# Causal mask moved from a TensorE product into VectorE's running-maximum pass, in a fused attention and low-rank-expert kernel

## The diff under test

The product with the mask table is left out of the score group. In the 256 diagonal units VectorE makes one instruction of the mask and the maximum: it adds the mask (bf16, in SBUF) to the scores, multiplies by -1, writes the negated scores back into PSUM, and takes the minimum over them and the running value. This takes the place of the reduction, and where there was an earlier unit also of the drain and the small minimum. The exponent reads those units with scale -1. The mask table grows to 128x1024 and is loaded before attention, not at the start. The other 384 units are as before.

```diff
-    C_MV = din("c_mv", (128, 512), BF16)
+    C_MV = din("c_mv", (128, 1024), BF16)
...
+        maskb = pview(poolf, "maskb", 1024, BF16, 28672)
...
                              krdup[64 * j:64 * j + 64, kb * 512:(kb + 1) * 512], start=False, stop=(kb != qt))
-            for j, kb in enumerate(kbs):
-                if kb == qt:
-                    m = e.matmul(pair(par)[:, j * 512:(j + 1) * 512], idb[:], mV[:], start=False, stop=True)
             m.then_inc(pe_sc, 1)
...
+            e.wait_ge(ld_mask, 16)
             for tick in range(plan.n + LAG + 2):
...
                     e.wait_ge(pe_sc, i + 1)
-                    if g == 0:
+                    if qt in blocks(qt, g):
+                        e.tensor_tensor_reduce(src, src, maskb[:, 1024 - 512 * len(blocks(qt, g)):1024], -1.0,
+                                               nm[(i - 2) % 8] if g > 0 else 3.0e38, ALU.add, ALU.min,
+                                               nm[i % 8]).then_inc(v_mx, 1)
+                    elif g == 0:
                         e.reduce_max(nm[i % 8], src, AX, negate=True).then_inc(v_mx, 1)
                     else:
                         e.reduce_max(nmg[i % 4], src, AX, negate=True)
...
-                    e.activation(probs[i % NPR][:, 0:wid], pair(i % 2)[:, 0:wid], ACT.Exp,
-                                 bias=nm[i % 8]).then_inc(s_exp, 1)
+                    e.activation(probs[i % NPR][:, 0:wid], pair(i % 2)[:, 0:wid], ACT.Exp, bias=nm[i % 8],
+                                 scale=-1.0 if qt in blocks(qt, g) else 1.0).then_inc(s_exp, 1)
...
-            e.dma_start(out=mV[:], in_=C_MV[:]).then_inc(ld_const, 16)
...
+            e.dma_start(out=maskb[:], in_=C_MV[:]).then_inc(ld_mask, 16)
             for p in range(2):
                 for k in range(8):
                     sp_load_pair(e, p, k)
```

More of the change, by code:

```diff
@@ L221, in build_nc @@
         pe_rg, s_rg = sem("pe_rg"), sem("s_rg")
-        ld_wk, ld_q, v_one = sems("ld_wk", 2), sems("ld_q", 2), sem("v_one")
+        ld_wk, ld_q, v_one, ld_mask = sems("ld_wk", 2), sems("ld_q", 2), sem("v_one"), sem("ld_mask")
         pe_ax, s_ax = sem("pe_ax"), sem("s_ax")
@@ L239, in build_nc @@
         idf = sbuf("idf", (128, 128), F32)
-        mV = sbuf("mV", (128, 512), BF16)
         stats = sbuf("stats", (128, 64), F32)
@@ L540, in pe_scores @@
                              qrp[p % 2][64 * j:64 * j + 64, (h % 2) * 1024 + qt * 128:(h % 2) * 1024 + (qt + 1) * 128],
-                             krdup[64 * j:64 * j + 64, kb * 512:(kb + 1) * 512], start=False, stop=(kb != qt))
-            for j, kb in enumerate(kbs):
-                if kb == qt:
-                    m = e.matmul(pair(par)[:, j * 512:(j + 1) * 512], idb[:], mV[:], start=False, stop=True)
+                             krdup[64 * j:64 * j + 64, kb * 512:(kb + 1) * 512], start=False, stop=True)
             m.then_inc(pe_sc, 1)
@@ L653, in dve_own @@
         def dve_own(e):
-            e.wait_ge(ld_const, 48)
+            e.wait_ge(ld_const, 32)
             for c in range(10):
@@ L1201, in _ @@
                 sp_output(e)
+    mybir.codegen_inst_isa_subclasses(nc)
     return nc
@@ L1281 @@
                                for d in range(8) for j in order])
-        mv = np.zeros((128, 512), dtype=np.float32)
+        mv = np.zeros((128, 1024), dtype=np.float32)
         jj = np.arange(128)[:, None]
-        mv[:, 0:128][np.arange(128)[None, :] > jj] = NEG_BIG
+        mv[:, 512:640][np.arange(128)[None, :] > jj] = NEG_BIG
         for k in range(1, 4):
             if order[k] > g:
-                mv[:, k * 128:(k + 1) * 128] = NEG_BIG
+                mv[:, 512 + k * 128:512 + (k + 1) * 128] = NEG_BIG
         def own_table(t):
```

## The program it belongs to

```python
def attention(xn, ...):                      # 2 sequences of 4096, D 4096, 32 heads
    c_q = xn @ w_q_down
    q_nope, q_rope = heads(c_q @ w_q_up_nope), rope(heads(c_q @ w_q_up_rope))
    c_kv, k_rope = xn @ w_kv_down, rope(xn @ w_k_rope)
    q_lat = einsum('bhsd,hdr->bhsr', q_nope, w_uk)
    scores = (einsum('bhsr,btr->bhst', q_lat, c_kv) + einsum('bhsd,btd->bhst', q_rope, k_rope)) / sqrt(192)
    scores = where(causal, scores, finfo.min)
    out_lat = einsum('bhst,btr->bhsr', softmax(scores), c_kv)
    return heads_to_cols(einsum('bhsr,hdr->bhsd', out_lat, w_uv)) @ w_out

def low_rank(xn, A, B, Wr):                  # 64 experts of rank 16, 16 of them gated
    G = softmax_of_top16(xn @ Wr.T)
    return einsum('nkr,kdr->nd', einsum('nd,krd->nkr', xn, A) * G[:, :, None], B) * 2.0

xn = layernorm(x)
return x + attention(xn, ...) + low_rank(xn, ...)
```

## Where the time went without the edit

| what | number |
|---|---|
| profiled execution / its span on core 2 | 2957.49 us / 2955.9 us |
| TensorE, VectorE, ScalarE busy over the span | 94%, 48%, 48% |
| in 1500 to 1900 us: TensorE, VectorE, ScalarE busy | 389.72, 302.34, 310.42 us of 400 |
| clock granted to TensorE in 1500 to 1900 us | 1.00 |
| in 2200 to 2400 us: TensorE busy, clock | 163.26 us of 200, 0.90 |
| chain that ended last: TensorE, mask product (L544) | 85%, 2.1% of the span |
| mask product (L544) in 1100 to 2200 us | 204 times, 390 ns in the record |
| exponent (L937) of a two-block unit, same stretch | 421 times, 1116 ns |

### Its profile

The page is one execution under the profiler, slowest core; times in us unless marked ns, Lnnn a source line. Parts: engine busy times, 40 slices in busy tenths (PEclk is TensorE's granted clock), DMA queues, the critical chain, the costliest instruction groups (busy, mean ns, idle before and its releaser), DMA issues.

```text
span 2955.9 us, 54696 instructions; the slowest of 8 cores (2921.9 to 2955.9 us)
## 1 busy us (share of the span) xinstructions
PE 2781.3 (94%) x18586; PEld 1458.3 (49%) x18928; DVE 1414.3 (48%) x2729; ACT 1410.7 (48%) x2167; POOL 225.9 (8%) x392
## 2 busy tenths in 40 slices
PE   2799998999999999999999999999999689999999
PEld 2444444555555555555555555555555334444444
DVE  5311004554444277777777777777777620000100
ACT  6200003545556477777777777777777510000000
POOL 0000000000000001111111111111110110000000
PEclk7799999889999999999999999999999889999999
DMA  9265424467664167887777788777677986766663
GB/s 266 48 111 104 89 58 125 131 135 192 181 174 157 45 113 144 152 148 135 134 137 146 143 140 145 143 136 134 133 142 139 162 188 139 140 136 146 144 144 93
DMA packets 700972, 404.16 MB, mean 137 GB/s; under 512 B 620256, under 2 KB 640992, under 8 KB 687008
## 3 DMA queue, kind: packets, MB, share of 16 engines
q1 hardware_dynamic: 681696, 305.22, 46.4%
q0 software_dynamic: 19008, 95.43, 19.8%
HBM read 304.84 MB, written 39.85 MB: 117 GB/s over the span
## 4 chain that ended last, share of the span: by engine, by line
PE 85%; ACT 5%; DMA 4%; issue 2%; SPq 2%; DVE 1%; ACTq 1%; DVEq 0%; POOL 0%; POOLq 0%
PE ps L595 15%; PE ps L381 15%; PE ps L517 8%; PE ps L461 7%; PE ps L511 7%; PE ps L535 7%; PE ps L574 7%; PE ps L539 6%; PE ps L600 4%; DMA probsT<-probs 3%; PE ps L481 3%; PE ps L544 2%; ACT probs L937 2%; PE ps L462 1%; PE ps L449 1%
## 5 line engine op out<-in xcount | busy, mean ns | idle before, releaser
L937 ACT ACTIVATE probs<-ps,stats 128x1024 bf16<-128x1024 f32 (+1 forms) x640 | 659.2, 1030 | 131.9 <-DVE stats L789 75.7
L787 DVE TENSOR_REDUCE stats<-ps 128x1 f32<-128x1024 f32 (+1 forms) x384 | 419.1, 1091 | 133.0 <-PE ps L544 85.6
L595 PE MATMUL ps<-woutb,attn_cat 128*128 128x512 bf16 x2001 | 450.1, 380 | 2.9 <-issue 0.4
L574 PE MATMUL ps<-vtm,probsT 128*128 128x130 bf16 x4608 | 372.7, 221 | 32.6 <-DMA probsT<-probs 31.4
L574 PEld LDWEIGHTS ps<-vtm,probsT 128*128 128x128 bf16 x4608 | 316.2, 98 | 120.3 <-issue 47.9
L785 DVE TENSOR_REDUCE stats<-ps 128x1 f32<-128x1024 f32 (+1 forms) x256 | 296.4, 1158 | 116.4 <-PE ps L539 81.2
L535 PE MATMUL ps<-kfm,qnp 128*128 128x512 bf16 x985 | 316.4, 382 | 28.4 <-ACT probs L937 15.7
L595 PEld LDWEIGHTS ps<-woutb,attn_cat 128*128 128x128 bf16 x2048 | 200.7, 98 | 242.9 <-issue 2.4
L381 PE MATMUL ps<-xnfmB,wbuf 128*128 128x512 bf16 (+1 forms) x1318 | 292.3, 381 | 2.8 <-DVE xnfmB L665 1.3
L812 DVE TENSOR_TENSOR outb<-ps,xdb 128x512 f32<-128x512 f32 x64 | 44.3, 692 | 512.4 <-PE ps L600 432.6
L517 PE MATMUL ps<-wuvb,ckvfm 128*128 128x256 bf16 x2048 | 266.3, 274 | 0.0
(11 more groups left out here) (116 smaller groups left out, 2719.2 us busy)
## 6 DMA issues: line engine op xcount, KB each, us to landing
xbuf_b<-xkv SPq DMA_DIRECT2D x48, 1024.0 KB, 9.9
woutb<-wout POOLq DMA_DIRECT2D x15, 2048.0 KB, 17.2
xbuf_a<-xkv SPq DMA_DIRECT2D x16, 1024.0 KB, 15.1
xdb<-xkv SPq DMA_DIRECT2D x64, 256.0 KB, 5.6
out_own<-outb SPq DMA_DIRECT2D x64, 256.0 KB, 4.6
wbuf<-wqd POOLq DMA_DIRECT2D x12, 1024.0 KB, 10.2
wqnb<-wqn POOLq DMA_DIRECT2D x32, 384.0 KB, 6.2
probsT<-probs SPq DMA_TRANSPOSE x640, 2.9
```

The source lines that it names most:

```text
L574: m = e.matmul(bank(4 + i % 2)[:, 0:130], probsT[i % NPT][:, k * 128:(k + 1) * 128], v4[h // 2 % 2][:, 8 * g + k, h % 2, :], start=(k == 0 ...
L595: e.matmul(bank(tt), attn3[:, fc, tt * 128:(tt + 1) * 128], w3[:, k, :], start=(half == 0 and k == 0), stop=False)
L787: e.reduce_max(nmg[i % 4], src, AX, negate=True)
L937: e.activation(probs[i % NPR][:, 0:wid], pair(i % 2)[:, 0:wid], ACT.Exp, bias=nm[i % 8]).then_inc(s_exp, 1)
```

## Forecast, written ahead of the run

TensorE was taken to set the pace in attention, busy 389.72 of 400 us. Gains of 28 us (two-block ticks) and 24 us (one-block ticks), 52 less 4 for ScalarE, gave 2910 us, between 2892 and 2948 us.

## On the chip

Run time went down by 0.78%.

The changed kernel took 2936.54 us (median) beside 2958.11 us for the kernel before, a ratio of 0.9922 with a 95% interval of 0.9902 to 0.9943: faster by 0.8%, about 22 us, less than half of what was forecast. The profiled execution of the changed kernel was its fastest (2928.58 us), so differences in the profiles are some us larger than that.

A forecast was written before the change was run, and what follows sets the result against it.

The forecast's parts named there:

- 28 us in two-block diagonal ticks: Attention, first fifteen pairs: 120 two-block ticks limited by TensorE each save the mask product's 0.23 us, 28 us in all.
- 24 in one-block diagonal ticks: Attention: 120 one-block ticks wait in turn for VectorE and ScalarE; shorter latency saves an estimated 0.2 us each, 24 us.
- 4 for ScalarE: Attention ticks: exponent, eviction and correction take about 2.0 us of ScalarE, so 4 us of the 52 may be lost.
- the price of a mask product: Attention ticks with equal other work: 2.41 us with a mask product, 2.18 without, so one product costs 0.23 us.
- in the 120 two-block ticks of the first fifteen pairs TensorE is the limit: Attention: TensorE sets the pace in all these ticks, so removing each mask product saves 0.23 us, 28 us together.
- 0.2 us in each of 120 one-block diagonal ticks, 24 us: Attention: product, and in three of four the small minimum with drain, leave the latency shared by two bank pairs.
- The fused pass holds nothing up: VectorE, masked ticks: fused pass at a plain pass's pace, about 1.8 us of VectorE per tick; at half pace, about 3010 us.
- The last pair, for which nothing was counted: Last pair of heads in attention: it waits for transposes and weights, so no gain was counted.

## Review

### Why the prediction was wrong in size

The forecast was 48 us less, as the sum of 28 us in two-block diagonal ticks and 24 in one-block diagonal ticks, less 4 for ScalarE. The kernel became 0.8% faster, 22 us in the median and 26.5 us of attention in the profiles. The direction was right, and so was the price of a mask product in a tick where TensorE sets the pace; that TensorE sets the pace in all two-block ticks was wrong, and the gain in one-block ticks was put too high. (A two-block tick handles two blocks of 512 keys, a one-block tick one; a pair of heads has 40 ticks, numbered from 0 as the pairs are.)

**Main cause: part of the gain was given back as waits for transposes that were held up by loads.** With the weight loads of later head pairs and the load of the low-rank operand taken out of the attention ticks of both kernels, the change shortened attention by 38.1 us; with them in place, by 26.5. The loads cost the kernel before 8.1 us and the changed kernel 19.7, so 11.6 us of the gain were lost to them, more than half of the 21.5 us between the 48 forecast and the 26.5 measured. These are lengths from one profiled execution of each kernel; the whole times agree in kind, with a gain of about 40 us without the loads and 22 with them.

**The failed step: "in the 120 two-block ticks of the first fifteen pairs TensorE is the limit".** In tick 7 of a pair, which is diagonal, it often is not. At tick 4 GpSimd issues the load of a later pair's weights, two transfers. In pairs 3 to 13 the transpose that tick 7 needs then lands 7.0 us after that issue before and 7.2 after (medians), although the exponent that it transposes had ended about when the load was issued; without the load it takes 2.9 us. The second of the two weight transfers lands at the same time in the median, 7.0 and 7.2 us after the issue. Before, TensorE began the rotary score products of tick 7 5.64 us after the issue, had 1.41 us of other work (read from the kernel without the loads), and was just about at the landing when it came. The change takes two mask products, 0.43 us, out of this stretch: TensorE is done at 5.42 + 1.20 = 6.62 us and waits: its mean wait there went from 0.35 to 0.81 us. Tick 7 lost 0.21 us with the loads away (2.39 to 2.18 us) and gained 0.41 with them (2.82 to 3.23). Counted from the two kernels without the loads, tick 7 cost pairs 1 and 3 to 13 together 5.2 us before and 11.3 after, which is nearly all that the loads cost these twelve pairs (5.2 and 11.5). Pair 2, into which the loads of the low-rank operand fall as well, went from 2.8 to 9.2 us of cost, at tick 7 and at more ticks behind it: the pair became 4.2 us longer with the change, and 6.2 us of its length went away when the low-rank load alone was moved ahead of attention. That makes 6.3 and 6.4 us of the 11.6; the last pair gave 1 us back. That the landing itself comes 0.2 us later after the change is not explained. Issues of transfers in the kernel before, 1100 to 2200 us (KB each, median us to landing, over all transposes and not those behind a load):

```profile
probsT<-probs SPq DMA_TRANSPOSE x525, 2.9
...
wukb<-wukT POOLq DMA_DIRECT2D x13, 256.0 KB, 4.6
wuvb<-wuvT POOLq DMA_DIRECT2D x13, 256.0 KB, 6.5
```

The Trainium skill says on its page "DMA: Bandwidth & Descriptors", section "Queues, rings and completion order", that each DMA engine takes turns between the queues that have work. The trace is in line with that, though it does not show the turns themselves: the transpose that takes 2.9 us without the weight load takes about 7 beside its 512 KB on another queue.

**The second mis-sized term: 0.2 us in each of 120 one-block diagonal ticks, 24 us.** With the loads away, the eight such ticks of a pair together became 1.04 us shorter, about 15.6 us for fifteen pairs. Nearly all of it is in the ticks of the pair's second head (0.98 us a pair). In those of the first head (0.06 us) the next score product waits for the exponent of the two-block unit before, which the change does not move. The timeline of the kernel after, core 2, shows one such tick (start us, us; idle before and what ended it):

```profile
1503.19 1.12 ACT L941 ACTIVATE probs<-ps,stats 128x1024 bf16<-128x1024 f32 x1
...
1503.65 0.40 PE L572 MATMUL ps<-vtm,probsT 128*128 128x130 bf16 x4
...
1504.46 0.38 PE L536 MATMUL ps<-kfm,qnp 128*128 128x512 bf16 x1 [0.40 <-ACT probs L941]
```

The exponent ends at 1504.31, and TensorE, which has little to do in a one-block tick, stood still for 0.40 us. Over 1100 to 2200 us the waits of the score products for an exponent grew from 4.9 to 17.1 us on core 0. This was read from the traces and not tried by an experiment of its own.

**What held.** A mask product is worth 0.20 to 0.22 us in seven of the eight two-block diagonal ticks of a pair, and 0.14 us in the last: without the loads these ticks lost 1.62 us a pair, 24 us in fifteen pairs against 28 forecast. The fused pass holds nothing up: from its start to the end of its read it takes 1.35 us for two blocks, where reduction, drain and minimum took 1.46; only in the quarter of the units that had no minimum it takes 0.07 us more. With the mask left out altogether an undisturbed pair took 78.99 us instead of 78.95. The other ticks together were 0.13 us a pair dearer, 2 us in all, where 4 us had been set aside for ScalarE; whether ScalarE is the cause is not shown. The last pair, for which nothing was counted, gave nothing without the loads and 1 us with them. The sum without the loads is then 24 + 16 - 2 = 38 us, as measured; the rest of the way down to 26.5 is the loads.

### What to carry to other kernels

Price a removed product in the stretch up to the next event that the engine does not set itself, such as a landing: if a transfer is issued at the head of the stretch and a landing is waited for at the end even a little (7.9 us in all on core 0 here, before the change), what is removed between the two can be lost, as it was here in the tick behind the weight load. Look at the same tick by its place in the loop, not at one good tick: 2.41 against 2.18 us for a tick with and without a mask product was true of most two-block diagonal ticks and false of the one behind the weight load. Where the unit behind a short one waits for a longer one two steps earlier, cutting the short one gave nothing (0.06 us a pair in four such ticks).

### What the runs showed of the hardware that was not expected

A VectorE pass that adds, multiplies, writes 128x1024 numbers back into the PSUM that it reads, and reduces, took 1233 ns without and 1293 ns with a running value, against 1225 ns for a reduction that writes one column. Its result comes by a second instruction of 142 ns, whose record begins about 0.08 us before the pass ends. The Trainium skill says on its page "VectorE: DVE Perf Modes", section "Two Vector instructions with no wait between them", that an operation which also writes out its accumulator is two instructions, as seen here. In the kernel after, core 7:

```profile
L785 DVE CUSTOM_DVE_ANT_0 ps<-ps,maskb 128x1024 f32<-128x1024 f32 x28 | 34.5, 1233 | 7.7 <-PE ps L540 6.4
```
